# Experts' first layers: a lead of four in place of three over the output layers

## The chip, the cores and the metric

The kernel runs on the eight NeuronCores of one Trainium2 chip, every core with two of the 16 sequences and with all weights; the cores do not talk to each other. The time is the device time in microseconds of the slowest core. TensorE is called PE, VectorE DVE, ScalarE ACT, GpSimd POOL, and SyncE, which issues the DMAs, SP.

## The reference

One decoder layer on x (16 x 56 x 256): causal self attention with 16 heads, an attention over itself and over a context of 1,500 positions with quantised inputs, and last a layer of 16 experts. Only this last part touches the change:

```python
t = xf * rsqrt(mean(xf * xf) + EPS) * norm_w               # M x 256
logits = t @ gate_w.T + gate_b                             # M x 16
vals, idx = top_k(logits, 4); gates_k = softmax(vals)
G = zeros((M, 16)).at[arange(M)[:, None], idx].set(gates_k)
h = einsum('mh,eoh->emo', t, w1) + b1                      # first layers
a = minimum(h[..., ::2], 7.0); b = clip(h[..., 1::2], -7.0, 7.0)
act = a * sigmoid(1.702 * a) * (b + 1.0)
y = einsum('emi,edi->emd', act, w2) + b2                   # output layers
x = x + einsum('me,emd->md', G, y)
```

A core has M = 112 rows. All 16 experts are computed for all rows; the gate is zero where an expert was not chosen.

## The kernel before

The program has four phases in a row: attention, cross attention, context, experts. Every engine has its own stream of instructions in program order, and semaphores tie them together. The change lies in the last phase, `expert_phase` (L1464 on).

For each expert e there are these steps:

- *Hidden layer* on PE, `hidden_layer(e)`, L1634: 8 fp32 matmuls, each recorded as two, so 16 rows (4 blocks of 128 outputs by 2 halves of the 256 inputs, source line L1639) with the weights as the stationary operand and the rows xT (128 x 112) streaming. They fill one PSUM bank `ph[e % 4]`. It waits for its weights (`w1_loaded`) and, at L1636, for `hid_read`, that is until DVE has read what expert e - 4 left in the same bank.
- *clip(e)* on DVE, L1568: two instructions of L1572 (the a half; `clipped` releases ACT), two of L1575 (the l half; `hid_read` frees the bank) and one of L1579, which multiplies the two.
- *Sigmoid* on ACT, L1553.
- *activate(e)* on DVE, L1585: the product with the sigmoid, into `aT[e % 3]`. It releases the output layer by `acted`.
- *Output layer* on PE, `output_layer(e)`, L1643: 2 matmuls, recorded as 4 (line L1648), with aT as the stationary operand and 256 columns of w2 streaming, into `py[e % 2]`. It waits for `acted`, for w2 and for the fold of expert e - 2.
- *fold(e)* on DVE, L1590: x + gate * y, straight out of PSUM. It waits for `made`, the end of output layer e.

The order on DVE is written out by hand: clip(0), gates, activate(0), and then for s = 1 to 15: clip(s), fold(s - 2), activate(s); last fold(14) and fold(15). At s = 1 the turned gates are copied (L1612) between clip(1) and activate(1); at s = 2 the bias term of the output layers is added (L1616) after clip(2) and before fold(0).

The order on PE is set by `AHEAD`: the matmuls of the logits (L1655), then the hidden layers 0 to AHEAD - 1, then the loop over s with

```python
if s == 0:
    pe.wait_ge(gate_step, GATED)
    pe.transpose(gates_at, gates[:], ...)        # L1662
if s + AHEAD < E:
    hidden_layer(s + AHEAD)
output_layer(s)
```

and, after output layer 0, the bias matmul (L1669), which waits for the copy of the turned gates. `NPH` is 4, the number of banks for hidden layers.

SP issues the loads of the weights (`load_w1` at L121, `load_w2` at L1527) in a fixed order: the first-layer weights of experts 0 to 8 during the context phase, the others between those of the second layers at the end of it. Only the second-layer weights of experts 14 and 15 wait for something of this phase, `made` of experts 0 and 1, whose buffers they take. The last instruction of SP stores x when the last fold is done (L1539).

Of the kernel before, what the change touches and what calls it, by code (L numbers as in the profile page):

```python
# [1462 lines left out]

def expert_phase(nc, k):  # L1464
    R2, NPH, NPY = 14, 4, 2
    BEST, AHEAD = 8, 3
    NB = 2 * I // 128
    with ExitStack() as ctx:
        def sb(name, shape, dt=F32):
# [203 lines left out]
def decoder_layer(nc, d, out):  # L1673
# [8 lines left out]
    with ExitStack() as whole:  # L1682
# [77 lines left out]
        with ExitStack() as context:  # L1760
# [10 lines left out]
            with ExitStack() as heads:  # L1771
# [14 lines left out]
                phases = [attention_phase(nc, k), cross_phase(nc, k)]  # L1786
            phases += [context_phase(nc, k)]
        phases += [expert_phase(nc, k)]

        with nc.Block() as block:  # L1790
# [106 lines left out]
```

## Time and profile before

| | |
|---|---|
| three runs | 394.13, 394.41, 392.06 us; median 394.13 us |
| the profiled execution | 391.4 us |
| its cores' spans | 388.0 to 389.6 us; core 5 is the slowest and the one shown |
| granted TensorE clock, mean of a core | 0.985 to 0.994 |
| the expert phase's first hidden layer to the end, core 5 | 341.9 to 389.6 us |

The span runs from the first to the last instruction of a core; 1.8 us of the profiled time lie around it. All other times are microseconds from the start of the span. The three runs are from other executions than the profiled one, so a difference found in the profile is added to their median.

### The profile page before, as it was taken

The numbers are of one execution on the slowest core, as the hardware profiler recorded it, in microseconds if no ns is written. First come the engines' busy times: TensorE is split into PE (matmuls) and PEld (weight loads), VectorE is DVE, ScalarE is ACT, GpSimd is POOL, SyncE is SP. The second block draws the span as 40 slices with busy tenths as digits, with TensorE's granted clock in tenths as the row PEclk, the third lists the DMA queues.
The fourth block names the chain that finished last, engine by engine and source line by source line (L and its number), as shares of the span: only waits on it lengthen the run. The fifth ranks groups of instructions, "written<-read, shape, count | busy, mean of one in ns | idle before, by whom it ended". The sixth has DMA issues, their size and how long they took to land.

```text
span 389.6 us, 6055 instructions; the slowest of 8 cores (388.0 to 389.6 us)
## 1 busy us (share of the span) xinstructions
PE 366.6 (94%) x2116; PEld 303.1 (78%) x2116; DVE 232.1 (60%) x597; ACT 204.2 (52%) x417; POOL 120.9 (31%) x111
## 2 busy tenths in 40 slices
PE   7599999998999999989799999999999989899996
PEld 6166776886756776767689999997999979789994
DVE  2786946553693758762654465337345555478786
ACT  1255665643867776752778567358556673131110
POOL 2324647666445363763003021003110152200000
PEclk9899999999999999998999999999999999999999
DMA  7996251820853330018597524334335279999000
GB/s 165 280 252 181 82 172 33 247 71 0 191 150 119 108 109 2 26 54 172 111 206 176 133 70 120 80 79 104 120 99 158 66 219 273 343 325 326 25 1 12
DMA packets 21149, 53.18 MB, mean 136 GB/s; under 512 B 2800, under 2 KB 7936, under 8 KB 20992
## 3 DMA queue, kind: packets, MB, share of 16 engines
q1 hardware_dynamic: 21120, 52.80, 48.4%
q8 instruction: 17, 0.28, 0.3%
q14 instruction: 12, 0.10, 0.1%
HBM read 52.58 MB, written 0.21 MB: 136 GB/s over the span
## 4 chain that ended last, share of the span: by engine, by line
PE 68%; DMA 7%; ACT 7%; DVE 6%; issue 6%; POOL 4%; SPq 1%; DVEq 0%; POOLq 0%; ACTq 0%
PE banks L1415 13%; PE banks L207 12%; PE banks L1393 11%; PE banks L1639 7%; PE banks L1401 5%; PE banks L1648 4%; DMA c_stage<-proj_w_dram 4%; PE banks L956 4%; DMA stageT<-ctxT_dram 2%; PE banks L618 2%; PE banks L653 2%; ACT c_P L1238 2%; DMA inv_dev<-deviation_rows 1%; POOL spare L518 1%; PE banks L647 1%
## 5 line engine op out<-in xcount | busy, mean ns | idle before, releaser
L1347 DVE TENSOR_TENSOR PT_lo<-banks,PT_hi 125x512 fp32r<-125x512 f32 x42 | 27.7, 686 | 36.4 <-ACT PT_hi L1251 36.3
L1415 PE MATMUL banks<-PT_hi,c_c_hi 125*128 125x256 f32 (+1 forms) x144 | 44.4, 308 | 0.9 <-ACT c_UT L1264 0.8
L1415 PE MATMUL banks<-PT_lo,c_c_hi 125*128 125x256 f32 (+1 forms) x144 | 43.3, 301 | 0.0
L1415 PE MATMUL banks<-PT_hi,c_c_lo 125*128 125x256 f32 (+1 forms) x144 | 43.3, 300 | 0.0
L1251 ACT ACTIVATE PT_hi<-banks 125x512 fp32r<-125x512 f32 x42 | 23.9, 596 | 36.4 <-PE banks L1401 36.4
L191 DVE TENSOR_REDUCE kss<-sq 125x4 f32<-125x512 f32 x48 | 32.4, 681 | 15.0 <-ACT sq L165 14.7
L1308 POOL TENSOR_TENSOR c_c_lo<-sq,c_c_hi 125x768 fp32r<-125x768 f32 x8 | 14.7, 1842 | 77.8 <-ACT c_c_hi L1284 77.8
L165 ACT ACTIVATE sq<-banks 125x512 f32<-125x512 f32 x48 | 28.8, 600 | 15.7 <-PE banks L207 15.5
L183 POOL TENSOR_TENSOR krs<-kss,mhalf 125x16 f32<-125x16 f32 x12 | 35.8, 2980 | 1.0
L1393 PE MATMUL banks<-cT_hi,q_hi 128*128 128x500 f32 x84 | 34.9, 415 | 0.6 <-ACT rows L222 0.6
L1393 PE MATMUL banks<-cT_hi,q_lo 128*128 128x500 f32 x84 | 33.4, 397 | 0.0
L1393 PE MATMUL banks<-cT_lo,q_hi 128*128 128x500 f32 x84 | 33.3, 397 | 0.0
L1245 ACT ACTIVATE c_P<-c_P,c_rsum 128x500 f32<-128x500 f32 x42 | 28.5, 704 | 2.5 <-DVE c_rsum L1342 2.5
L618 PE MATMUL banks<-w,a_xT 128*112 128x512 f32 x48 | 24.2, 630 | 4.6 <-DMA w<-w_dram 4.6
L1415 PEld LDWEIGHTS banks<-PT_hi,c_c_hi 125*128 125x128 f32 x144 | 27.3, 189 | 1.6 <-issue 1.2
L1332 DVE CUSTOM_DVE_ANT_0 c_P<-banks,inv_dev 128x1500 f32<-128x1500 f32 x12 | 20.7, 1721 | 13.0 <-PE banks L1393 13.0
L1238 ACT ACTIVATE c_P<-c_P,c_ebias 128x1500 f32<-128x1500 f32 x14 | 21.7, 1551 | 12.2 <-DVE c_ebias L1338 12.2
L1401 PE MATMUL banks<-ident,c_P 128*125 128x128 f32 x168 | 24.0, 277 | 4.4 <-ACT c_P L1245 3.4
L1401 PEld LDWEIGHTS banks<-ident,c_P 128*125 128x125 f32 x168 | 22.0, 187 | 7.6 <-ACT c_P L1245 6.4
L1415 PEld LDWEIGHTS banks<-PT_lo,c_c_hi 125*128 125x128 f32 x144 | 27.3, 190 | 0.5
L1415 PEld LDWEIGHTS banks<-PT_hi,c_c_lo 125*128 125x128 f32 x144 | 27.3, 189 | 0.0
L1553 ACT ACTIVATE d_sg<-d_a 128x224 f32<-128x224 f32 x16 | 6.2, 390 | 33.6 <-DVE d_a L1572 33.5
(273 smaller groups left out, 875.8 us busy)
## 6 DMA issues: line engine op xcount, KB each, us to landing
w<-w_dram SPq DMA_DIRECT2D x24, 512.0 KB, 5.5
stageT<-ctxT_dram SPq DMA_DIRECT2D x15, 250.0 KB, 5.9
w_in_q<-w_dram SPq DMA_DIRECT2D x7, 512.0 KB, 6.0
d_w<-w_dram SPq DMA_DIRECT2D x14, 256.0 KB, 13.0
d_w<-w_dram SPq DMA_DIRECT2D x6, 512.0 KB, 14.1
sq<-ctx_dram SPq DMA_DIRECT2D x8, 375.0 KB
stageT<-proj_w_dram SPq DMA_DIRECT2D x9, 256.0 KB, 6.0
spare<-attn_wo_dram SPq DMA_DIRECT2D x4, 512.0 KB, 5.8
```

The costliest lines, as they stand in the source:

```text
L165: act.activation(k.sq[u % 4], k.p_keys[u % 2][0:TT_C], ACT.Square, scale=float(D) ** -0.5).then_inc(k.k_squared, 1)
L183: pool.tensor_tensor(out, sums, half, ALU.pow).then_inc(k.k_powed, 1)
L191: dve.tensor_reduce(out, k.sq[u % 4], AX_X, ALU.add).then_inc(k.k_summed, 1)
L207: ins = pe.matmul(k.p_keys[u % 2][0:TT_C].rearrange("p g e -> p (g e)"), x[:, kc, t0:t0 + TT_C], w[:, kc, half * CH:(half + 1) * CH], star ...
L618: pe.matmul(k.pj[n % 2], xT[:, kc, :], k.w[n % NW][:, kc, :], start=kc == 0, stop=False)
L1238: act.activation(P[i % 2][:], P[i % 2][:], ACT.Exp, scale=SCALE, bias=ebias[:, i % 2:i % 2 + 1], accum_out=esum[:, i % 4:i % 4 + 1]).then_ ...
L1245: act.mul(at, at, rsum[:, i % 4:i % 4 + 1]).then_inc(scaled, 1)
L1347: dve.tensor_tensor(k.PT_lo[0:TT_C, at[0], at[1], :], turned_at(i, r), k.PT_hi[0:TT_C, at[0], at[1], :].bitcast(F32), ALU.subtract).then_i ...
L1393: ins = pe.matmul(scores(i)[:, t, :], x[:, kc, b, m * QR:(m + 1) * QR], c[:, kc, :], start=n == 0, stop=n == len(terms) - 1)
L1401: ins = pe.transpose(turned_at(i, r)[:, a, :], P[i % 2][:, j * TT_C:(j + 1) * TT_C], k.ident[:])
L1415: ins = pe.matmul(mixed_at(n, kc), c[:, j, kc * 128:(kc + 1) * 128], p[0:TT_C, slots(n), j, :], start=j == 0 and t == 0, stop=j == NT_C - ...
L1639: ins = pe.matmul(ph[e % NPH][:, j, :], k.w1[e][:, kc, j * 128:(j + 1) * 128], xT[:, kc, :], start=kc == 0, stop=kc == KC - 1)
```

## The change

The constant `AHEAD` of the expert phase goes from 3 to 4. PE therefore does four hidden layers, 0 to 3, before it turns the gates, and from then on puts hidden layer s + 4, in place of s + 3, ahead of output layer s; output layers 12 to 15 have no hidden layer ahead of them, where it was 13 to 15. Nothing changes on DVE, ACT, POOL and SP, nor in the number of banks.

```diff
 def expert_phase(nc, k):
     R2, NPH, NPY = 14, 4, 2
-    BEST, AHEAD = 8, 3
+    BEST, AHEAD = 8, 4
     NB = 2 * I // 128
```

## Rows read from the trace of the kernel before

**Rows 1.** The page, part 1: busy time, share of the span, instructions.

```profile
PE 366.6 (94%) x2116; PEld 303.1 (78%) x2116; DVE 232.1 (60%) x597; ACT 204.2 (52%) x417; POOL 120.9 (31%) x111
```

**Rows 2.** Timeline of PE, core 5: start us, us, what, count, [idle before <-releaser].

```profile
341.88 5.59 PE L1639 MATMUL banks<-d_xT,w_in_q 128*128 128x112 f32 x48
347.31 0.26 PE L1662 MATMUL banks<-ident,d_gates 112*16 112x112 f32 x1
...
349.19 1.03 PE L1648 MATMUL banks<-d_w,d_aT 128*112 128x256 f32 x4
...
350.76 2.04 PE L1639 MATMUL banks<-d_xT,w_in_q 128*128 128x112 f32 x16
352.64 1.03 PE L1648 MATMUL banks<-d_w,d_aT 128*112 128x256 f32 x4
...
361.42 1.93 PE L1639 MATMUL banks<-d_xT,sq 128*128 128x112 f32 x16
...
379.01 1.03 PE L1648 MATMUL banks<-d_w,d_aT 128*112 128x256 f32 x4
379.87 1.94 PE L1639 MATMUL banks<-d_xT,experts_in_p 128*128 128x112 f32 x16
381.64 1.89 PE L1648 MATMUL banks<-experts_in_p,d_aT 128*112 128x256 f32 x8
383.55 1.12 PE L1648 MATMUL banks<-d_w,d_aT 128*112 128x256 f32 x4
385.71 1.12 PE L1648 MATMUL banks<-d_w,d_aT 128*112 128x256 f32 x4 [1.04 <-DVE d_aT L1585]
```

**Rows 3.** Windows of core 5: busy us by engine, PEclk, DMA share, GB/s.

```profile
377.24:379.87 2.63, 2.63 (x21) 2.49 (x20) 2.15 (x7) 0.39 (x1) 0.00 (x0) 1.00 0.01 3
...
385.71:387.38 1.67, 1.12 (x4) 0.62 (x4) 0.82 (x2) 0.00 (x0) 0.00 (x0) 1.00 0.00 0
```

**Rows 4.** Timeline of DVE in the tail, core 5.

```profile
380.07 0.48 DVE L1590 SCALAR_TENSOR_TENSOR x<-banks,d_gates,x 112x256 f32<-112x256 f32 x1 [0.39 <-PE banks L1648]
...
382.71 0.48 DVE L1590 SCALAR_TENSOR_TENSOR x<-banks,d_gates,x 112x256 f32<-112x256 f32 x1 [0.39 <-PE banks L1648]
383.11 0.38 DVE L1585 TENSOR_TENSOR d_aT<-d_l,d_sg 128x224 f32<-128x224 f32 x1
383.41 0.57 DVE L1572 TENSOR_SCALAR d_a<-banks,d_bT 128x112 f32<-128x112 f32 x2
...
384.88 0.48 DVE L1590 SCALAR_TENSOR_TENSOR x<-banks,d_gates,x 112x256 f32<-112x256 f32 x1
385.27 0.38 DVE L1585 TENSOR_TENSOR d_aT<-d_l,d_sg 128x224 f32<-128x224 f32 x1
...
386.87 0.48 DVE L1590 SCALAR_TENSOR_TENSOR x<-banks,d_gates,x 112x256 f32<-112x256 f32 x1 [0.81 <-PE banks L1648]
```

**Rows 5.** Timeline of all engines at the start of the phase, core 5.

```profile
346.12 0.23 DVE L1606 TENSOR_SCALAR d_gates<-d_pick,d_total 112x16 f32<-112x16 f32 x1
...
348.04 0.26 DVE L1612 COPY d_GT<-banks 16x112 f32<-16x112 f32 x1
...
350.87 0.43 DVE L1616 TENSOR_TENSOR x<-banks,x 112x256 f32<-112x256 f32 x1 [0.82 <-PE banks L1669]
```

**Rows 6.** Timeline of DVE in the middle, core 5: clip(4)'s second pair.

```profile
354.89 0.57 DVE L1575 TENSOR_SCALAR d_l<-banks,d_bT 128x112 f32<-128x112 f32 x2
```

**Rows 7.** The issues of line L121: the last one, and the landings of all 16.

```profile
L121 SPq DMA_DIRECT2D experts_in_p<-w_dram x1: 892/892/892, 348.5 to 348.5; - x1
...
DMA to landing us min/median/max: 3.5/11.6/15.3
```

**Rows 8.** A window of core 6 at the start of its expert phase.

```profile
340.00:342.00 2.00, 2.00 (x11) 2.00 (x11) 0.93 (x7) 1.32 (x2) 0.00 (x0) 0.50 0.98 369
```

## Prediction

> **What bounds the kernel now.** I read the page first, then windows, then the timelines of the last stage. On the page PE is busy 94% of the span and DVE 60% [rows 1], but that is a mean over four phases; the change lies in the last one alone, so only the stretch from 341.88 us to the end counts.
>
> In PE's timeline [rows 2] H(e) is the group of 16 matmuls of L1639 for expert e and O(e) the group of 4 of L1648; they are told apart by their order (H0 to H2 are the 48 at 341.88). In the middle one expert takes H 1.77 us (the start at 381.64 less the one at 379.87; the ends of matmuls overlap, so starts are subtracted) plus O 0.87 us (379.87 less 379.01, with the rounding), together the 2.64 us by which fold(12) at 382.71 follows fold(11) at 380.07 [rows 4]. The row of the window 377.24:379.87 has PE busy 2.63 of 2.63 us, DVE 2.15, ACT 0.39 [rows 3]. So PE is the bound there and has no hole: from 341.88 to the end of O13 it waits for nobody. More lead cannot make a full engine faster.
>
> DVE's timeline [rows 4] shows what is less visible: DVE does not run ahead of PE. Its loop is fold(s-2), activate(s), clip(s+1), and the row at 382.71 says that fold sat idle 0.39 us for PE's O. So fold(s-2) is tied to the end of O(s-2), and activate(s), on which O(s) depends, is tied to that fold. While PE has hidden layers left this costs nothing. In the tail it does. From fold(12) at 382.71 to fold(13) at 384.88 DVE takes 2.17 us without any idle time, and then PE waits for DVE: O15 at 385.71 has 1.04 us idle before it, released by activate(15) [rows 2, 4]. So the last three experts are bound by DVE, and the end is fold(15) at 386.87 us.
>
> **The change, part by part.**
> *Number of instructions.* None is added or removed; the 256 recorded matmuls of L1639 and the 64 of L1648 stay. H(s+4) is put before O(s) where H(s+3) was. PE has the same work in another order.
>
> *Start.* H3, now behind the transpose of the gates at 347.31, moves ahead of it. H0 to H3 then last 1.77 us longer, so the transpose comes at 347.31 + 1.77 = 349.08. It waits for nothing: the gates are ready at 346.12 + 0.23 = 346.35 [rows 5], before either time. Behind the waiting copy of the gates (L1612) on DVE, now at 348.04 [rows 5], are queued activate(1) and clip(2). The copy will wait until 349.08 + 0.26 = 349.34, a new stall of 1.3 us. Who waits for that? activate(1) ends near 350.0 and O1 will start only at 352.64 + 1.77 = 354.41, so 4.4 us of PE's work cover it. The bias matmul (L1669) stands behind O0 and moves with it, and its addition on DVE goes from 350.87 to 352.64; H5's wait is for clip(1), which is done ahead of the copy. Cost 0; without that cover it would be up to 1.3 us.
>
> *Middle.* Each O(s), s = 0 to 11, has one more H before it and starts 1.77 us later (O0 at 350.96, O11 at 379.01 + 1.77 = 380.78). H(e) starts one O earlier, 0.87 us. PE stays full, if its new waits are covered. H(s+4) now waits (L1636) for the reads by clip(s) of the same PSUM bank. clip(4) ends its reads at 354.89 + 0.57 = 355.46, plus the shift of 1.77 gives 357.23; H8 would start at 361.42 - 0.87 = 360.55 [rows 2, 6]. 3.3 us to spare, in every expert, as the pattern repeats. Cost 0.
>
> *Loads.* H(e) asks for its weights 0.87 us earlier (1.6 for H4). The slowest landing of any first-layer load took 15.3 us, and the last of them was issued at 348.5, for H15 [rows 7]: landed at 363.8 at the latest, wanted at 379.0. The load of the last two second-layer weights waits for `made`, 1.77 us later for the first, and O14 reads it only at 383.55: nothing. SP has nothing else behind it but the store.
>
> *Tail, where the sum is made.* O12 starts at 381.64 as before: 16 hidden layers and 12 output layers precede it in both orders. But O11 goes right ahead of it, at 380.78 and not 379.01, and fold(11) with it:
> - fold(11): 380.07 + 1.77 = 381.84 us.
> - O12 ends before DVE is back, so fold(12) is set by DVE's own loop: 381.84 + 2.17 = 384.01 (was 382.71, +1.30).
> - fold(13): 384.01 + 2.17 = 386.18 (was 384.88, +1.30).
> - from fold(13) to fold(15), through activate(15) and O15, the rows give 386.87 - 384.88 = 1.99 us: fold(15) at 388.17 (was 386.87).
>
> In one line: DVE enters the tail 1.77 us later, and wins back 2.64 - 2.17 = 0.47 us in the one step that had been paced by PE and now is not: +1.30 us. The store behind fold(15) is unchanged. Said another way, the hidden layer moved forward was the cover for DVE's work in the tail; now four experts and not three are left to DVE when PE runs out of first layers.
>
> *The unknown.* PE now has three waits (before O13, O14, O15) where it has two. Whether TensorE's clock stays up for O15 no row of before shows. The window of O15 has 1.00 after a wait of 1.04 us [rows 3]. Core 6 has a stretch at 0.50, that is 1.2 GHz, with 11 hidden matmuls in 2.00 us [rows 8], 0.182 us each where 16 take 1.77 us at full clock, 0.111 each: 1.64 times as long. O15's 1.12 us would then be 1.84, +0.7 us; a gain isn't possible as the clock is already at its upper level. I take 0, because the nearest row, with waits of the same length, shows 1.00; 0.7 stays in the range.
>
> A rule that speaks against the change: the Trainium skill, TensorE: Matmul & The Clock Gate, section "A second HAM failure mode: psum-queue depth-cycling", tells of a kernel that cycles through PSUM banks, leaves small idle times between its groups of matmuls and so loses the clock again and again. The four banks would be cycled without spare here. By that rule the range's upper end would be nearer; PE's busy time of 2.63 of 2.63 us speaks against such idle times.
>
> **The sum.** The profiled execution took 391.4 us (span 389.6), so 392.7 after. The runs shown have a median of 394.13, 2.7 us above the profiled one; the difference of 1.30 goes on top of it: 394.13 + 1.30 = 395.4 us. A measurement of this kernel tells about 1%, 3.9 us, from no change, so this is "same".
>
> **Rivals.**
> (a) *The tail gets shorter.* H15 ends 0.87 us earlier; if clip(15) waited for it, the end would come 0.87 us earlier, 393.3 us. Against: clip(15) starts at 383.41, 1.8 us after O12 followed H15 on PE at 381.64, and its row names no wait for PE [rows 2, 4]. 4 in 100.
> (b) *PE has hidden headroom.* In the window of one expert the weight loads are busy 2.49 of 2.63 us [rows 3]; if the 0.14 us in each of 12 experts were waiting that a longer lead removes, that is -1.7 us, which with my +1.3 gives 394.13 + 1.3 - 1.7 = 393.7 us. Against: the missing part lies in O, whose 4 weight loads are shorter than its 4 streams of 256 columns, and PE is busy throughout. The Trainium skill, Perfetto Trace Analysis, section "Identifying the Most-Contended Engine", wants the load of TensorE judged by the busy share of LDWEIGHTS and not of matmuls; by that 95% of the stage is taken and 5% might be had. 2 in 100.
> (c) *Slower by the bank ring.* With four banks and a lead of four, H(s+4) waits for clip(s). If DVE fell behind by more than the 3.3 us to spare, each of 12 hidden layers would wait out two reads of 0.57 us, 1.14 us: 12 x 1.14 = +13.7 us, 409 us; it passes 1% from the fourth such wait. For it: PE and DVE then wait for each other. Against: DVE needs 2.15 of each 2.63 us and is paced by O, so it does not fall behind. 3 in 100.
> (d) *The clock falls before O15*: +0.7 us more, 396.1 us. 5 in 100.
> (e) *The order does nothing*, if PE's waits put H(s+4) where H(s+3) completed before, so that fold(11) stays at its place: 394.1 us. The same slack of 3.3 us speaks against. 2 in 100.
>
> **How the numbers follow.** The forecast gets 84 in 100; all but (c) lie within 1% of 394.13. The spread of the runs is larger than the effect: the three runs are 392.06 to 394.41 and the profiled one 391.4. Shifted by 1.30 the four are 392.7 to 395.7; the rivals below (a at 2.1 and b at 1.7 less than the forecast) take the low end a little down, to 392.4, and the 0.7 of (d) the high end up to 396.4, with the rounding 396.5. Faster by over 1%: no rival reaches it, 0.02 for what I did not see. Slower by over 1%: (c) and what I did not see, 0.05. Within 1%: 0.93.
>
> **What the changed profile would show.** The transpose of the gates about 7.2 us behind the start of H0 and not 5.4; a wait of some 1.3 us on DVE before the copy of L1612; starts of O0 to O11 at the same distance of 2.64 us from each other, but 1.77 us later after H0; PE at 2.63 of 2.63 and no wait of L1639 for DVE; in DVE's rows fold(12) without a wait for PE; three waits of PE for activate, before O13, O14 and O15; and from the start of H0 to the start of fold(15) 388.17 - 341.88 = 46.3 us where it is 386.87 - 341.88 = 45.0. I am wrong if a row of L1639 waits for `d_a` or `d_l`, if fold(12) still waits for PE, or if the clock of O15's window is below 1.00.

## The result

| | before | after |
|---|---|---|
| median of 20 runs | 393.32 us | 394.35 us |
| ratio after / before | | 1.0032, 95% interval 1.0020 to 1.0044 |
| profiled execution shown | 391.4 us | 395.42 us |
| spans of the eight cores | 388.0 to 389.6 us | 388.0 to 393.6 us |

Executions in which a die, that is four of the eight cores, ran slower at a lower clock are left out of the ratio. The change costs 0.32%, which is 1.3 us (0.8 to 1.7 us by the interval). It is real, since 1 lies outside the interval, and it is far less than the 1% within which the prediction calls a time the same.

The two profiled executions differ by 4.0 us, and most of that is not the change: the spans of before happened to be short, and the slowest core of after had its TensorE clock halved for a while (below). So I compare the last stage by itself, with one distance, D: from the start of H0 (first group of L1639) to the start of fold(15) (last row of L1590), core by core. Before, five cores have 44.98 or 44.99 us and three have 46.6; after, seven cores have 46.29 or 46.30 us and one has 47.93. The three and the one ran a stretch at the start of the stage at half clock; "clock up" below means a core without such a stretch within D. On cores with the clock up the change costs 46.29 - 44.98 = 1.31 us.

PE's timeline of the kernel after, core 0, a core with the clock up throughout the stage; its rows answer to those of before in [rows 2]:

```profile
342.10 7.38 PE L1639 MATMUL banks<-d_xT,w_in_q 128*128 128x112 f32 x64
349.31 0.26 PE L1662 MATMUL banks<-ident,d_gates 112*16 112x112 f32 x1
349.41 1.95 PE L1639 MATMUL banks<-d_xT,w_in_q 128*128 128x112 f32 x16
351.20 1.03 PE L1648 MATMUL banks<-d_w,d_aT 128*112 128x256 f32 x4
...
379.24 1.94 PE L1639 MATMUL banks<-d_xT,experts_in_p 128*128 128x112 f32 x16
381.01 1.03 PE L1648 MATMUL banks<-d_w,d_aT 128*112 128x256 f32 x4
381.88 2.16 PE L1648 MATMUL banks<-experts_in_p,d_aT 128*112 128x256 f32 x8
385.07 1.12 PE L1648 MATMUL banks<-d_w,d_aT 128*112 128x256 f32 x4 [1.04 <-DVE d_aT L1585]
387.24 1.12 PE L1648 MATMUL banks<-d_w,d_aT 128*112 128x256 f32 x4 [1.04 <-DVE d_aT L1585]
```

Counted from the start of H0, the transpose of the gates comes at 7.21 us (5.43 before), O0 at 9.10 (7.31), O11 at 38.91 (37.13): later by 1.78 to 1.79 us. H15 comes at 37.14 (37.99), 0.85 us earlier. O12 comes at 39.78 (39.76), at its old place. Behind it stands the loss: two waits of 1.04 us for `d_aT` where [rows 2] have one.

DVE's timeline of the same core, first at the copy of the gates and then in the tail, to be held against [rows 4] and [rows 5]:

```profile
347.95 0.39 DVE L1579 SCALAR_TENSOR_TENSOR d_l<-d_l,d_a 128x224 f32<-128x224 f32 x1
349.61 0.26 DVE L1612 COPY d_GT<-banks 16x112 f32<-16x112 f32 x1 [1.27 <-PE banks L1662]
...
352.88 0.42 DVE L1616 TENSOR_TENSOR x<-banks,x 112x256 f32<-112x256 f32 x1 [1.24 <-PE banks L1669]
...
379.44 0.48 DVE L1590 SCALAR_TENSOR_TENSOR x<-banks,d_gates,x 112x256 f32<-112x256 f32 x1 [0.39 <-PE banks L1648]
...
382.08 0.48 DVE L1590 SCALAR_TENSOR_TENSOR x<-banks,d_gates,x 112x256 f32<-112x256 f32 x1 [0.39 <-PE banks L1648]
...
384.25 0.48 DVE L1590 SCALAR_TENSOR_TENSOR x<-banks,d_gates,x 112x256 f32<-112x256 f32 x1
...
386.40 0.48 DVE L1590 SCALAR_TENSOR_TENSOR x<-banks,d_gates,x 112x256 f32<-112x256 f32 x1
...
388.39 0.48 DVE L1590 SCALAR_TENSOR_TENSOR x<-banks,d_gates,x 112x256 f32<-112x256 f32 x1 [0.81 <-PE banks L1648]
```

The steps from fold to fold are 2.64 us while the bracket names PE, that is while DVE is paced by output layers, and 2.17 and 2.15 us once the bracket is gone. In [rows 4] fold(12) still has its bracket; here fold(12), at 384.25, has none (386.40 is fold(13), 388.39 is fold(15)). DVE's own pace begins one expert earlier, from a start that is 1.78 us later.

Two windows of the same core answer to [rows 3]: one expert in the middle, and O15 with its fold.

```profile
379.24:381.88 2.64, 2.64 (x22) 2.48 (x21) 2.15 (x7) 0.39 (x1) 0.00 (x0) 1.00 0.01 3
387.24:388.90 1.66, 1.11 (x4) 0.62 (x4) 0.82 (x2) 0.00 (x0) 0.00 (x0) 1.00 0.00 0
```

PE is as full as before, and no row of L1639 waits for DVE. The waits of this core from 342 to 390 us (total, times, longest):

```profile
PEld banks L1648 <- DVE d_aT L1585: 3.3, 3, 1.5
PE banks L1648 <- DVE d_aT L1585: 2.1, 2, 1.0
```

### The profile page after: what moved, and what is told of

Its sections match the earlier page's. It is cut to its first block, busy times and chain, and to the rows that moved or that the text cites. A ratio compares the mean times of both kernels' runs of the same rounds, so it can differ in the third digit from the quotient of the medians.

```text
span 393.6 us, 6055 instructions; the slowest of 8 cores (388.0 to 393.6 us)
## 1 busy us (share of the span) xinstructions
PE 370.4 (94%) x2116; PEld 306.0 (78%) x2116; DVE 233.1 (59%) x597; ACT 204.1 (52%) x417; POOL 120.8 (31%) x111
## 4 chain that ended last, share of the span: by engine, by line
PE 72%; issue 6%; DVE 6%; ACT 5%; DMA 5%; POOL 4%; SPq 2%; DVEq 0%; POOLq 0%; ACTq 0%
PE banks L1415 15%; PE banks L207 12%; PE banks L1393 10%; PE banks L1639 8%; PE banks L1401 4%; PE banks L1648 4%; PE banks L956 3%; DMA stageT<-ctxT_dram 3%; DMA inv_dev<-deviation_rows 2%; PE banks L618 2%; PE banks L653 2%; PE banks L1426 1%; ACT c_P L1238 1%; POOL spare L518 1%; PE banks L1441 1%
## 5 line engine op out<-in xcount | busy, mean ns | idle before, releaser
L1415 PE MATMUL banks<-PT_hi,c_c_hi 125*128 125x256 f32 (+1 forms) x144 | 44.3, 308 | 0.9 <-ACT c_UT L1264 0.8
```

Source lines behind the costliest of these rows:

```text
L1415: ins = pe.matmul(mixed_at(n, kc), c[:, j, kc * 128:(kc + 1) * 128], p[0:TT_C, slots(n), j, :], start=j == 0 and t == 0, stop=j == NT_C - ...
```

## The experiments

The tail theory is that of the prediction: the stage is paced by PE until it runs out of first layers, then by DVE; a longer lead puts one expert more into the second part. Its rivals: the start (the stall of the gates' copy, which did appear), the four PSUM banks, and the clock. In the names, "four, then three" is a lead of four up to output layer 7 and of three from output layer 8 on, "clip early" is another order on DVE, and "filled" has extra matmuls ahead of the stage.

| kernel | D expected | D measured, clock up | ratio to before, 95% | mean core |
|---|---|---|---|---|
| four, then three | 45.0 | 44.99 | 0.9987 (0.9953 to 1.0021) | -0.1 |
| three, then four | 46.3 | 46.29 | 1.0035 (1.0005 to 1.0065) | +1.2 |
| lead 5 | 47.6 | 47.60 | 1.0089 (1.0046 to 1.0132) | +3.1 |
| lead 2 | 45.0 to 45.1 | 45.16 to 45.18 | 1.0036 (1.0022 to 1.0051) | +0.2 |
| lead 4, clip early | 45.0 to 45.3 | 45.12 | 1.0007 (0.9990 to 1.0023) | +0.2 |
| lead 3, clip early | 44.3 to 44.5 | 44.36 | 0.9973 (0.9953 to 0.9993) | -0.9 |
| three, then two | 44.1 to 44.3 | 44.28 | 0.9975 (0.9958 to 0.9991) | -0.8 |
| lead 6 | near 69 | 82.7 to 86.5, all cores | 1.0998 (1.0967 to 1.1029) | |
| before, filled | 45.0 on all cores | 44.97 to 44.99 on all | 0.9993 (0.9972 to 1.0013) | -0.5 |
| three, then two, filled | 44.3 on all cores | 44.28 on all | 0.9986 (0.9962 to 1.0009) | -1.2 |

The ratio is taken against runs of the kernel before on the same chip; that of lead 6 rests on two executions. The last column is the difference in us of the mean span of all cores whose mean clock was above 0.97 (50 to 210 spans a side). Its uncertainty is 0.3 to 0.6 us. It averages over cores, where the time of a run is that of its slowest core.

### Where the 1.3 us are: start or tail

The order on PE was made variable, and two mirror images were run: LATE is the lead from O8 on.

```diff
-    BEST, AHEAD = 8, 3
+    BEST, AHEAD, LATE = 8, 4, 3
...
+            given = AHEAD
...
-                if s + AHEAD < E:
-                    hidden_layer(s + AHEAD)
+                while given < min(E, s + 1 + (AHEAD if s < 8 else LATE)):
+                    hidden_layer(given)
+                    given += 1
```

> D is the distance from the start of H0 to the start of fold(15), on a core whose clock stays at 1.00: 44.98 us with a lead of three, 46.29 with four. This kernel has a lead of four up to O7 and three from O8 on, so the start is that of the changed kernel and the tail that of the kernel before. Tail theory (DVE enters the tail 1.77 us later and wins 0.47 back): D = 45.0, and the ratio to before is 1.000. Start theory (the late turning of the gates and the 1.3 us wait on DVE cost it): D = 46.3 and a ratio of 1.003. Bank theory (waits for the four PSUM banks, spread over the middle): about half, D = 45.6.

> The mirror image: a lead of three up to O7, four from O8 on. The start is that of the kernel before, the gates' copy does not wait. Tail theory: D = 46.3, ratio 1.003. Start theory: D = 45.0, ratio 1.000. Bank theory: about 45.6.

Measured: D = 44.99 us on the six cores of the first with the clock up, and 46.29 us on four of the second. The first kernel has the late gates and the stall of 1.3 us on DVE in full, and nothing of the cost:

```profile
DVE d_GT L1612 <- PE banks L1663: 1.3, 1, 1.3
DVE x L1616 <- PE banks L1671: 1.2, 1, 1.2
PE banks L1648 <- DVE d_aT L1585: 1.0, 1, 1.0
```

These are the waits of its core 0 from 339 to 386 us. The third line is the one wait in the tail that the kernel before has, back from two. The second kernel has the old start and the new tail; the folds of its core 3, from fold(10) on:

```profile
379.12 0.48 DVE L1590 SCALAR_TENSOR_TENSOR x<-banks,d_gates,x 112x256 f32<-112x256 f32 x1 [0.39 <-PE banks L1648]
381.76 0.48 DVE L1590 SCALAR_TENSOR_TENSOR x<-banks,d_gates,x 112x256 f32<-112x256 f32 x1 [0.39 <-PE banks L1648]
383.93 0.48 DVE L1590 SCALAR_TENSOR_TENSOR x<-banks,d_gates,x 112x256 f32<-112x256 f32 x1
386.08 0.48 DVE L1590 SCALAR_TENSOR_TENSOR x<-banks,d_gates,x 112x256 f32<-112x256 f32 x1
```

The loss of the bracket comes at fold(12), as in the changed kernel. That rules out the start theory, and also a cost spread over the middle, which would have given 45.6 us for both.

### The dose: leads of 5, 2 and 6

```diff
-    BEST, AHEAD = 8, 3
+    BEST, AHEAD = 8, 5
```

> A lead of five. Tail theory: every step of the lead leaves one expert more to DVE in the tail, 1.77 - 0.47 = 1.30 us each, so D = 44.98 + 2.60 = 47.6 and a ratio of 1.0066. H(s+5) then waits for clip(s+1), which follows O(s-2) by fold 0.40, activate 0.30 and the two reads 1.06, 1.8 us with the semaphores, where PE comes to it after H and O, 2.64 us: 0.8 us to spare, no wait of L1639. Bank theory: waits of L1639 for d_l in the middle, and D well above 48. Start theory: another 1.77 us of stall of the gates' copy, D = 48 only if that is not covered.

D is 47.60 us on cores 0 and 1, 2.62 us over before, so each further step from three on costs 1.31 us. The tail of core 0 on PE has three waits, one more than with a lead of four:

```profile
379.90 1.89 PE L1648 MATMUL banks<-d_w,d_aT 128*112 128x256 f32 x8
381.81 1.12 PE L1648 MATMUL banks<-experts_in_p,d_aT 128*112 128x256 f32 x4
383.96 1.12 PE L1648 MATMUL banks<-experts_in_p,d_aT 128*112 128x256 f32 x4 [1.04 <-DVE d_aT L1585]
386.12 1.12 PE L1648 MATMUL banks<-d_w,d_aT 128*112 128x256 f32 x4 [1.04 <-DVE d_aT L1585]
388.28 1.12 PE L1648 MATMUL banks<-d_w,d_aT 128*112 128x256 f32 x4 [1.04 <-DVE d_aT L1585]
```

The ratio was expected at 1.0066 and came at 1.0089; with only four executions its interval holds both. The profiled execution shows a loss that the expectation left out: on six of the eight cores TensorE's clock fell in the tail. Cores 3, 4 and 7 among them had no slow stretch at H0 and still have D of 48.1 to 48.5 us. Core 3, windows over the last output layers:

```profile
386.00:388.00 2.00, 0.99 (x4) 0.49 (x4) 1.90 (x8) 0.39 (x1) 0.00 (x0) 1.00 0.00 0
388.00:390.00 2.00, 1.72 (x4) 0.81 (x4) 0.59 (x2) 0.00 (x0) 0.00 (x0) 0.60 0.00 0
```

O15 took 1.72 us there instead of 1.12, and 1.78 and 2.05 us on cores 2, 5 and 6. Before the clock fell PE had done three groups of 1.12 us with waits of 1.04 us between them; on core 0, above, it stayed up after the same.

> A lead of two. Tail theory: H15 stands ahead of O13, ends 0.87 us later and is what clip(15) waits for, at 382.5 on the clock of the profile before where clip(15) began at 383.41: 0.9 us won in the tail. Against it, PE has only H0 and H1 ahead of the gates, 3.54 us, and waits for them from 345.4 to 346.4, 0.9 to 1.0 us. Sum: D = 45.0 to 45.1, ratio 1.000. A theory by which less lead is a gain as such, -1.3 us like the step from four to three: D = 43.7, ratio 0.997. A theory by which lead hides latency in the middle: waits of L1648 for d_aT there, D above 46.

The edit is AHEAD = 2. D came out 0.2 us over before, 0.06 to 0.08 above the range expected. Both parts of the sum are there: PE waits 0.72 us for the gates (`PE banks L1662 <- DVE d_gates L1606: 0.7, 1, 0.7` among the waits of core 3), and its wait before O15 shrinks from 1.04 to 0.61 us. So a shorter lead is not a gain as such. The ratio of 1.0036 is more than D explains and was not expected; the mean core is only 0.2 us slower. In the profiled execution a core that came late to H0 (core 1, at 342.47 us; only core 7 came later, at 342.60) was also one with the slow stretch of the clock, and it is the slowest by 1.5 us. Whether that is chance I did not test.

> A lead of six with four banks. H(s+6) waits for clip(s+2), which on DVE comes behind fold(s-1), and so behind O(s-1), the matmul group just ahead of H(s+6) on PE: PE then waits for fold 0.40, activate 0.30, the two reads 1.06 and the semaphores, near 2.0 us for each of ten hidden layers. Bank theory at this lead, and the point from which it holds: D near 69 us, 24 us more than before, and waits of L1639 for d_l. If the ring is no limit: 44.98 + 3 x 1.30 = 48.9 us.

The edit is AHEAD = 6. The four banks do bind here, and in the way described: on core 5 L1639 waits for DVE 10 times, 19.7 us, the first 1.71, the second 2.48, the others 1.94 us each.

```profile
PE banks L1639 <- DVE d_l L1575: 19.7, 10, 2.5
```

The other 14 to 17 us were not expected. Nearly all of them are the clock again, which falls between these waits: from H6 on, the groups of matmuls of core 5 take together some 16 us longer than groups with the clock up. The 16 matmuls of one hidden layer on core 5, in two windows, the first H7 and the second H9:

```profile
362.46:365.98 3.52, 3.52 (x16) 3.52 (x17) 0.35 (x1) 0.00 (x0) 0.00 (x0) 0.50 0.10 32
377.20:379.05 1.85, 1.85 (x17) 1.85 (x17) 0.35 (x1) 0.00 (x0) 0.00 (x0) 1.00 0.00 0
```

3.52 us at 0.50 (1.2 GHz), 1.85 us at 1.00 (2.4 GHz): at the lower level the group takes 1.90 times as long. Between the leads of five and six lies the point from which the bank ring decides, and behind it the loss is some 39 us by the ratio, not 1.3 us a step.

### DVE's order in the tail

If the tail is bound by what stands in front of what on DVE, the lead of four can be kept and the time won back without touching PE. clip(s+1) was put ahead of fold(s-2) from s = 3 on:

```diff
             for s in range(1, E):
-                clip(s)
+                if s < 4:
+                    clip(s)
...
+                if 3 <= s < E - 1:
+                    dve.wait_ge(acted, s)
+                    clip(s + 1)
                 if s >= 2:
                     fold(s - 2)
```

> A lead of four as in the changed kernel, but DVE does clip(s+1) ahead of fold(s-2) from s = 3 on, with a wait on its own activate(s-1) ahead of it. Same work on every engine. Tail theory: what was lost is DVE's order, by which two reads and a product (1.47 us) stand behind a fold that waits for PE. With clip(s+1) done while DVE would wait, DVE enters the tail one clip ahead, and only fold, activate and half of the next clip hang on O: the 1.3 us come back, D = 45.0 to 45.3 (46.29 in the changed kernel), ratio 1.000 to 1.001. If the loss lay in the start, in the banks or in PE's order as such: D = 46.3, ratio 1.003.

> The kernel before with the same order on DVE. Tail theory: PE's 1.04 us wait before O15 shrinks, D = 44.3 to 44.5 (44.98 before), ratio 0.998. Rival: DVE's extra wait on itself eats it, D = 45.0.

With a lead of four D is 45.11 to 45.12 us on the three cores with the clock up, 1.17 us less than in the changed kernel. Its core 3 has one wait for `d_aT` in the tail, where the changed kernel has two (L1652 here is L1648 of before):

```profile
381.46 2.16 PE L1652 MATMUL banks<-experts_in_p,d_aT 128*112 128x256 f32 x8
384.78 1.98 PE L1652 MATMUL banks<-d_w,d_aT 128*112 128x256 f32 x8 [1.17 <-DVE d_aT L1585]
```

With a lead of three it is 44.36 us, 0.62 us better than before, and the ratio of 0.9973 lies clear of 1. In the tail of its core 3 the hidden layers end and O12 and O13 follow as in [rows 2], but PE waits 0.69 us once, and O14 and O15 then run in one piece:

```profile
377.87 1.93 PE L1643 MATMUL banks<-d_xT,experts_in_p 128*128 128x112 f32 x16
379.64 1.89 PE L1652 MATMUL banks<-experts_in_p,d_aT 128*112 128x256 f32 x8
382.22 1.98 PE L1652 MATMUL banks<-d_w,d_aT 128*112 128x256 f32 x8 [0.69 <-DVE d_aT L1585]
```

(The edit moves PE's lines by 4: L1643 is L1639, L1652 is L1648.)

The two kernels also show what is left: under the same order on DVE a lead of four is still 45.12 - 44.36 = 0.76 us slower than one of three. The early clip makes the longer lead cheaper, 0.76 in place of 1.31 us, but not free.

### The lead that the tail wants

> A lead of three up to O7, so that the gates are covered, and of two from O8 on. Tail theory: clip(15) starts at the end of H15, at 382.5 on the clock of the profile before and not at 383.41, so D = 44.98 - 0.7 to 0.9 = 44.1 to 44.3, ratio 0.998. Rival, that a lead of three is the optimum because clip must never wait for H: D = 45.0 or above.

The edit is that of the first two, with AHEAD 3 and LATE 2. D is 44.28 us, and the ratio 0.9975. PE's tail on core 0:

```profile
381.36 1.93 PE L1639 MATMUL banks<-d_xT,experts_in_p 128*128 128x112 f32 x16
383.13 1.03 PE L1648 MATMUL banks<-experts_in_p,d_aT 128*112 128x256 f32 x4
384.00 1.03 PE L1648 MATMUL banks<-d_w,d_aT 128*112 128x256 f32 x4
385.64 1.12 PE L1648 MATMUL banks<-d_w,d_aT 128*112 128x256 f32 x4 [0.61 <-DVE d_aT L1585]
```

H15 now stands behind O12 and covers DVE's work one expert later, and one wait of 0.61 us is left. In D a tail with a lead of two, three, four and five takes 44.28, 44.98, 46.29 and 47.60 us: the first step is worth 0.70 us, the others 1.31. At two, clip on DVE waits 0.39 us for each hidden layer, so there DVE has begun to be held by PE's first layers.

### The clock at the start of the stage

In the profiled executions of the kernels with leads of two to six, 29 of 80 cores needed some 1.63 us more for the first hidden layers. The slowest core of after is one; its windows from the start of H0 at 342.89:

```profile
342.80:345.00 2.20, 2.20 (x13) 2.20 (x13) 0.93 (x7) 1.21 (x2) 0.00 (x0) 0.54 0.97 312
345.00:347.00 2.00, 2.00 (x14) 2.00 (x14) 0.31 (x2) 0.58 (x2) 0.00 (x0) 0.65 1.05 328
347.00:349.00 2.00, 2.00 (x20) 2.00 (x20) 1.79 (x10) 0.39 (x1) 0.00 (x0) 1.00 0.92 316
```

Just ahead of the logits, 0.4 us before H0, PE sits idle 0.73 us for the scaled xT:

```profile
342.51 0.54 PE L1655 MATMUL banks<-d_gw,d_xT 128*112 128x16 f32 x4 [0.73 <-ACT d_xT L1545]
```

The clock is still 1.00 in the window 342.00:342.80, which holds most of that idle piece. Seven matmuls were put there whose result nobody reads, behind the transposes of xn:

```diff
             ins.then_inc(x_turned, 1)
+            for n in range(7):
+                pe.matmul(k.banks[0:T2, 7, 0:T2], k.core[:, n, :], k.core[:, n + 1, :], start=True, stop=True)
```

> The kernel before with seven more matmuls whose result nobody reads (112 columns, 0.10 us each) behind the transposes of xn, where PE sits idle 0.74 us for the scaled xT. In every kernel so far one to five of the eight cores run H0 to H2 at a granted clock of 0.50 for a while, and take 1.63 us longer. If the idle 0.74 us ahead of the logits is what lets the clock fall, no core has a D above 45.0 now and the ratio is near 0.998; if it comes from the waits further ahead, in the context phase, two or three of eight cores still have 46.6 and the ratio is 1.000.

> Both together, the candidate for the fastest: a lead of three up to O7, two from O8, and the seven filling matmuls. Tail theory: D = 44.3 on every core with the clock up. Ratio 0.998 if the filling does nothing, 0.995 to 0.997 if it keeps the clock up.

None of the 16 cores had the slow stretch: H0 to H2 take 5.59 us on every one, D is 44.97 to 44.99 and 44.28 to 44.29. In place of the idle piece core 2 of "before, filled" has

```profile
342.50 0.88 PE L1634 MATMUL banks<-core 128*112 128x112 f32 x7
343.47 0.54 PE L1657 MATMUL banks<-d_gw,d_xT 128*112 128x16 f32 x4
```

With 29 of 80 before, 16 without one by chance has a probability of (1 - 0.36)^16, under 0.1%, if the cores are independent. The two filled kernels ran on another chip than the other experiments, and no unfilled kernel was traced there, so no trace excludes that this chip has no slow stretch anyway. The granted clock speaks against it: over the cores of the kernel before its mean is 0.987 there and 0.988 on the two other chips of the experiments. Yet the ratios are 0.9993 and 0.9986, with 1 inside both intervals: below what was expected. The mean core gained 0.5 us, near the 0.36 x 1.63 = 0.6 us that the slow stretches cost it; for the slowest core, which makes the time, no gain can be told. The combination is not shown to be faster; of all kernels run, the two whose ratios lie clear of 1 on the good side are "lead 3, clip early" and "three, then two".

## Why the prediction was right

*PE is full in the middle and more lead cannot help.* Right: 2.64 of 2.64 us in the window of after.

*The start costs nothing.* Right. The transpose came 7.21 us behind H0 (7.2 predicted), the copy waited 1.27 us (1.3 predicted), and the kernel "four, then three" has that stall at no cost.

*The banks have 3.3 us to spare.* Right for a lead of four: no wait of L1639. The size was confirmed at its edge: each step of the lead takes one round of 2.64 us from the 3.3, which leaves 0.7 at a lead of five (no wait of L1639 on core 0) and -2.0 at six, where the waits are 1.94 us.

*The tail: +1.77 - 0.47 = +1.30 us.* Right: 1.31 us by D, 1.3 us by the ratio. fold(11) 1.79 us later, fold(12) and fold(13) by DVE's own 2.17 and 2.15 us.

*Three waits of PE where it has two.* Counted wrongly between two rows. The row of PE has two waits of 1.04 us where it had one; the row of the weight loads has three (3.3 us) where it had two (1.9 us). The third, before O13, is short and hidden in the group of 2.16 us that was 1.89. It is not on the path, as DVE is late anyway.

*The clock falls before O15: 5 in 100, 0.7 us.* Not in the profiled execution of after, whose O15 takes 1.12 us on all eight cores. But the mechanism exists with a lead of four: in "three, then four" it took 2.05 us on one core of eight, core 0, at a clock of 0.50 (window 382.55:384.60), with D 47.21, 0.92 us more. The price of 0.7 was too low by 0.2. It was scaled by 1.64 from a count of 11 matmuls in 2.00 us [rows 8], but such a count takes in matmuls that lie only partly in the window; a whole hidden layer at 0.50 took 1.90 times as long, and O15 1.83 times.

```profile
380.39 1.12 PE L1648 MATMUL banks<-d_w,d_aT 128*112 128x256 f32 x4 [1.04 <-DVE d_aT L1585]
382.55 2.05 PE L1648 MATMUL banks<-d_w,d_aT 128*112 128x256 f32 x4 [1.04 <-DVE d_aT L1585]
```

*The absolute time.* 395.4 was predicted and 394.35 measured, within the range. Most of the difference of 1.05 us is in what the step was added to: the three runs shown had a median of 394.13 us, all 20 have 393.32, 0.81 us less. The rest is that the two medians differ by 1.03 us and not by 1.30; both lie inside the interval of 0.8 to 1.7 us.

*The rivals.* (a) A shorter tail needs clip(15) to wait for H15; with DVE's old order that case exists only with a lead of two, where clip begins with a wait of 0.39 us for PE, and it is in both of the faster kernels. (b) No headroom appeared: the window's weight loads are 2.48 us where they were 2.49. (c) No wait at a lead of four or, on core 0, of five; true at a lead of six, and then not 13.7 but some 39 us, since ten waits near 1.94 us take the place of twelve of 1.14, the tail has three steps of 1.31 and the clock falls too. With the +1.30 counted, such waits would pass 1% from the third on, not from the fourth. (e) The order did change, and fold(11) with it.

## What to carry to other kernels

A lead between two steps of a pipeline has a cost at the end: work of the full engine that is done ahead no longer covers the other engine's work in the tail. Look up which engine paces which in the middle (a short wait that repeats names the pacer), what pace the second engine has by itself, and count how many rounds are left to it when the first runs out. Here each further step of the lead cost the time of the work moved ahead (one hidden layer, 1.77 us) less the difference of the two paces (2.64 - 2.17 = 0.47 us). This held from a lead of three to one of five; the step from two to three cost 0.70 us in the tail. Use a long lead where a latency must be covered (here the gates, at the start), a short one at the end.

## What the runs showed of the hardware

- TensorE's granted clock fell to 0.50 (1.2 GHz) where PE was idle only in pieces of 1.04 us between groups of matmuls of 1.12 us: by O15 on one core of eight in "three, then four" and on six in the lead of five. In the lead of six, with waits of 1.94 us in every round, it fell and came back again and again (0.50 over H7, 1.00 over H9 on core 5). The Trainium skill, TensorE: Matmul & The Clock Gate, section "A second HAM failure mode: psum-queue depth-cycling", tells of a kernel that cycles through PSUM banks, leaves small idle times between its groups of matmuls and so loses the clock again and again. The trace of the lead of six agrees with it; at a lead of four PE has no idle time in the middle for it to act on.
- One idle piece of 0.73 us, behind the matmuls of the context phase and the filling ones that the kernel already has, stood ahead of a stretch at 0.50 that cost 1.63 us on 29 of 80 cores; with it filled, on none of 16, which were on another chip.
- D repeats within 0.02 us from core to core and from execution to execution when the clock is up, while the time of the kernel before varies by 3.0 us over the three runs and the profiled one. A change of 1.3 us in 394 is read far better from such a distance than from the time.
